# Routed FFN: the high activations times both halves of the second layer's weights in one product of 512 columns, the two halves of a bank added up at the end

### Which function is being tuned?

```python
def _L1_ffn_ref(inputs, Wg, bg, Wt, bt, W1, b1, W2, b2):
    x = inputs.reshape(-1, inputs.shape[-1])            # 4096 x 256
    gate = softmax(x @ Wg + bg, axis=-1)                # 8 experts
    thr = sigmoid(x @ Wt + bt) * 0.125
    w = (gate - thr) * (gate - thr >= 0)
    w = w / where(sum(w) == 0, 1, sum(w))
    h = gelu(einsum('td,edf->etf', x, W1) + b1[:, None, :])   # 8 x 4096 x 1024
    eo = einsum('etf,efd->etd', h, W2) + b2[:, None, :]       # 8 x 4096 x 256
    return einsum('te,etd->td', w, eo).reshape(inputs.shape)
...
x = x + _L1_ffn_ref(_layernorm(x), L1_ffn_Wg, ...)
```

### Which lines change?

The high and low parts of the weights, two tensors before, become one tensor `WS`, so that a slice of both halves is one operand of 2 x 256 columns. In `down`, `hS_hi` times both halves of the second layer's weights is one matmul of 512 columns over a whole bank; `hS_lo` times the high half goes into the bank's first 256 columns. A step of `down` has 8 matmuls in place of 12. At the end of a chunk VectorE makes 8 operations of 256 columns in place of 4, in the order of the diff: first halves of tiles 0 and 1, second halves of 0 and 1, then the same of 2 and 3. A bank is free (`acc`) after the operation on its second half. The first halves of tiles 0 to 2 no longer wait for the end of the whole step but for their own tile (`sum`); the second half of a tile waits for its first half. GpSimd's two memsets at the start use its own chain semaphore in place of `pad`.

```diff
-    W = {x: sb(f"W_{x}", [P, 2, NP * PW], F32R) for x in ("hi", "lo")}
+    WS = sb("WS", [P, 2, 2, NP * PW], F32R)
+    W = {"hi": WS[:, 0], "lo": WS[:, 1]}
...
+    def w2_both(u, f):
+        return WS[:, :, u, KD * FF1 + f * D:KD * FF1 + (f + 1) * D]
...
-                dve.wait_ge(s["mm2"], (n + 1) * F1)
-                for t in range(c * TC, (c + 1) * TC):
-                    dve.scalar_tensor_tensor(tile(t), bank[t % TC][:, 0:D], wt[:, e, t:t + 1], tile(t),
-                                             ALU.mult, ALU.add).then_inc(s["acc"], 1)
+                for pair in ((0, 1), (2, 3)):
+                    for u in pair:
+                        t = c * TC + u
+                        if u < TC - 1:
+                            dve.wait_ge(s["sum"], n * (TC - 1) + u + 1)
+                        else:
+                            dve.wait_ge(s["mm2"], (n + 1) * F1)
+                        dve.scalar_tensor_tensor(tile(t), bank[u][:, 0:D], wt[:, e, t:t + 1], tile(t),
+                                                 ALU.mult, ALU.add).then_inc(link.sem, 1)
+                        link.n += 1
+                    for u in pair:
+                        t = c * TC + u
+                        dve.wait_ge(link.sem, link.base + link.n - 1 + u % 2)
+                        dve.scalar_tensor_tensor(tile(t), bank[u][:, D:2 * D], wt[:, e, t:t + 1], tile(t),
+                                                 ALU.mult, ALU.add).then_inc(s["acc"], 1)
...
-                    j = 0
-                    for x, y in PAIRS:
-                        i = pe.matmul(bank[t][:, 0:D], hS[x][:, m % NH, t * P:(t + 1) * P], w2(y, e % 2, f),
-                                      start=f == 0 and j == 0, stop=f == F1 - 1 and j == 2)
-                        j += 1
+                    pe.matmul(bank[t].rearrange("p (x d) -> p x d", x=2), hS["hi"][:, m % NH, t * P:(t + 1) * P],
+                              w2_both(e % 2, f), start=f == 0, stop=False)
+                    i = pe.matmul(bank[t][:, 0:D], hS["lo"][:, m % NH, t * P:(t + 1) * P], w2("hi", e % 2, f),
+                                  start=False, stop=f == F1 - 1)
+                    if f == F1 - 1 and t < TC - 1:
+                        i.then_inc(s["sum"], 1)
                 i.then_inc(s["mm2"], 1)
```

More of the change, by code:

```diff
@@ L1620, in routed_ffn @@
     PAIRS = (("hi", "hi"), ("hi", "lo"), ("lo", "hi"))
-    s = {n: k.sem(f"e_{n}") for n in ("small stat rstd pad wg z zt zhi zlo gps gt gtt lk routed rexp b2 biased "
-                                      "whi wlo mm1 h hs mm2 acc dve pool").split()}
+    s = {n: k.sem(f"e_{n}") for n in ("small stat rstd wg z zt zhi zlo gps gt gtt lk routed rexp b2 biased "
+                                      "whi wlo mm1 h hs mm2 sum acc dve pool").split()}
     s_raw = [k.sem(f"e_raw{i}") for i in range(NS)]
@@ L1655, in _ @@
                          allow_slow_non_contiguous=True).then_inc(s["small"], 16)
-            sp.wait_ge(s["pad"], 2)
+            sp.wait_ge(s["pool"], 2)
             sp.dma_start(bg[0:NE, :], a["L1_ffn_bg"].rearrange("(p c) -> p c", c=1),
@@ L1676, in _ @@
             link = Link(pool, s["pool"])
-            pool.memset(Wg[:, :, NE + 1:NL], 0.0).then_inc(s["pad"], 1)
-            pool.memset(bg[:], 0.0).then_inc(s["pad"], 1)
+            link(pool.memset(Wg[:, :, NE + 1:NL], 0.0))
+            link(pool.memset(bg[:], 0.0))
             for b in range(B):
@@ L1767, in _ @@
             dve.wait_ge(s["small"], 5 * 16)
-            dve.wait_ge(s["pad"], 2)
+            dve.wait_ge(s["pool"], 2)
             link(dve.tensor_copy(WgS["hi"][:], Wg[:]))
```

### What does the profiler show before the change?

The page is one execution under the profiler, slowest core; times in us unless marked ns, Lnnn a source line. Parts: engine busy times, 40 slices in busy tenths (PEclk is TensorE's granted clock), DMA queues, the critical chain, the costliest instruction groups (busy, mean ns, idle before and its releaser), DMA issues. The chain is left out here.

```text
span 3032.1 us, 41857 instructions
## 1 busy us (share of the span) xinstructions
PE 2659.9 (88%) x14756; PEld 2112.7 (70%) x14756; DVE 1568.7 (52%) x3071; ACT 1425.6 (47%) x2472; POOL 684.7 (23%) x526
## 2 busy tenths in 40 slices
PE   4797896987956558999959999999999999999999
PEld 3565665665642335555448899999999999999998
DVE  5746547447469855555475544434434434444433
ACT  3474574664736412333235554444444444444444
POOL 4673755746820222222120000000000000000000
PEclk7698797896978758999979999999999999999999
DMA  2000000000000000000020000000000000000000
GB/s 81 1 1 2 1 1 2 1 2 0 1 29 0 0 16 1 1 0 0 0 60 11 11 11 11 15 11 13 13 11 15 11 11 15 11 11 8 8 22 29
DMA packets 38470, 34.11 MB, mean 11 GB/s; under 512 B 12876, under 2 KB 33792, under 8 KB 38144
## 3 DMA queue, kind: packets, MB, share of 16 engines
q1 hardware_dynamic: 38272, 31.53, 3.6%
HBM read 27.33 MB, written 4.19 MB: 10 GB/s over the span
## 5 line engine op out<-in xcount | busy, mean ns | idle before, releaser
L1741 DVE TENSOR_TENSOR hS_lo<-hF,hS_hi 128x512 fp32r<-128x512 f32 x512 | 354.8, 693 | 827.1 <-ACT hS_hi L1847 826.2
L1844 ACT ACTIVATE hF<-psum,b 128x512 f32<-128x512 f32 x512 | 353.1, 690 | 733.6 <-PE psum L1905 733.5
L1920 PE MATMUL psum<-W_hi,hS_lo 128*128 128x256 f32 x2048 | 579.1, 283 | 0.0
L1920 PE MATMUL psum<-W_lo,hS_hi 128*128 128x256 f32 x2048 | 578.9, 283 | 0.0
L1920 PE MATMUL psum<-W_hi,hS_hi 128*128 128x256 f32 x2048 | 578.5, 282 | 0.0
L1920 PEld LDWEIGHTS psum<-W_hi,hS_hi 128*128 128x128 f32 x2048 | 390.0, 190 | 28.1 <-issue 3.5
L1920 PEld LDWEIGHTS psum<-W_lo,hS_hi 128*128 128x128 f32 x2048 | 390.4, 191 | 18.0
L1920 PEld LDWEIGHTS psum<-W_hi,hS_lo 128*128 128x128 f32 x2048 | 390.4, 191 | 0.0
L1847 ACT ACTIVATE hS_hi<-psum,b 128x512 fp32r<-128x512 f32 x512 | 349.0, 682 | 0.0
L1905 PE MATMUL psum<-zT_hi,W_hi 128*128 128x512 f32 x1024 | 324.9, 399 | 2.5 <-DVE zT_lo L1702 2.5
L1905 PE MATMUL psum<-zT_lo,W_hi 128*128 128x512 f32 x1024 | 319.6, 393 | 0.0
(11 more groups left out here) (336 smaller groups left out, 4301.3 us busy)
## 6 DMA issues: line engine op xcount, KB each, us to landing
rawe<-in_L_ffn_W_dram SPq DMA_DIRECT2D x64, 256.0 KB, 2.7
X<-in_x_dram SPq DMA_DIRECT2D x4, 1024.0 KB, 11.2
out_dram<-X SPq DMA_DIRECT2D x8, 512.0 KB, 2.9
b<-in_L_ffn_b_dram SPq DMA_DIRECT2D x1, 1024.0 KB, 7.3
H<-in_L_ffn_w_down_dram SPq DMA_DIRECT2D x1, 704.0 KB, 6.9
H<-in_L_ffn_w_gate_dram SPq DMA_DIRECT2D x1, 640.0 KB, 4.6
H<-in_L_ffn_w_up_dram SPq DMA_DIRECT2D x1, 640.0 KB, 5.8
rWl<-in_L_xattn_Wlkv_dram SPq DMA_DIRECT2D x1, 512.0 KB
```

Of the source, the lines that this page charges most:

```text
L1741: dve.tensor_tensor(hS["lo"][:, m % NH, :], hF[:, m % 2, :], f32(hS["hi"][:, m % NH, :]), ALU.subtract).then_inc(s["hs"], 1)
L1844: act.activation(hF[:, m % 2, :], bank[4 + m % 2][:], ACT.Gelu_apprx_tanh, bias=bias)
L1920: i = pe.matmul(bank[t][:, 0:D], hS[x][:, m % NH, t * P:(t + 1) * P], w2(y, e % 2, f), start=f == 0 and j == 0, stop=f == F1 - 1 and j == 2)
```

### How long did it take before?

| | before |
|---|---|
| median of 3 executions | 3027.79 us |
| profiled execution, its own time | 3033.97 us |
| its span | 3032.1 us, 41857 instructions |
| TensorE matmuls busy | 2659.9 us (88%), 14756 |
| TensorE weight loads busy | 2112.7 us (70%) |
| VectorE busy | 1568.7 us (52%) |
| ScalarE busy | 1425.6 us (47%) |
| chain that ended last | L1920 (`down`) 24%, L1905 (`up`) 23% |
| mean granted TensorE clock | 0.916 |

### What happened to the run time?

Slower: a run takes 2.7% more time than it did.

| | before | after |
|---|---|---|
| median, 5 executions each | 3027.79 us (3020.41 to 3030.67) | 3108.72 us (3105.21 to 3115.77) |
| ratio | | 1.027 (1.0249 to 1.0291) |
| span of the profiled execution | 3032.1 us | 3106.6 us |
| first product of `up` to the end of the span | 3032.1 - 1557.1 = 1475.0 us | 3106.6 - 1550.3 = 1556.3 us |

The kernel became 81 us slower. The last row takes out the three layers ahead, which the change doesn't touch and which ended 7 us apart in the two profiled executions: the routed FFN alone grew by 81.3 us.

What follows compares the result with a forecast made beforehand. TensorE was taken to bound the routed FFN. From 3028 us, minus 13 for cheaper products, plus 93 for waits at chunk boundaries and 2 for the last adds, came about 3110 us; expected 3112 us, range 3080 to 3150 us.

Steps and rivals of the forecast that it cites:

- TensorE bounds the layer, and its wait is a pure loss: Routed FFN: TensorE's matmuls fill the stretch at clock 1.00; it has no later slack to win a stall back.
- The merged product saves little: `down`: one product of 512 columns for two of 256 saves about 0.007 us, 12 to 14 us over 512 steps.
- The adds come 0.39 us apart, waits or not: VectorE at a chunk's end: adds start 0.39 us apart, and the eight were expected at the same distance.
- bad case: Chunk's end: waits between adds break their overlap, distance 0.48 us, stall some 2.1 us a chunk, about 3150 us.
- The single-tile signals don't help behind the split: Chunk's end: new waits on single tiles don't help, since the split before the adds sets their start.
- The stall of 1.45 to 1.5 us a chunk: Next chunk's `down` waits for banks freed by eight adds: 1.45 to 1.5 us a chunk, 91 to 95 us in all.
- No wait in the kernel before, with a slack falling to 0.15 us: Kernel before, chunk's end: banks come free 0.24 us, falling to about 0.15 us, before `down` reaches them; no wait.
- Which release sets the stall: Chunk's end: stall summed over banks, about 0.55 us before bank 0, some 0.8 before bank 2, plus remainders at 1 and 3.
- 63 boundaries alike: Routed FFN: the same stall counted at all 63 chunk boundaries, 91 to 95 us together.
- The other side, about 3015 us if the adds were hidden: Chunk's end: first halves' adds ahead of the split or otherwise hidden, `down` never waits, 3015 us; chance of faster 0.05.

### Why was the prediction right, and where its terms were off?

The forecast was 3112 us (3080 to 3150), slower; measured were 3108.72 us. **The main cause: at each end of a chunk VectorE frees the four banks with eight adds in place of four, these stand behind a split in its order and so start 0.70 us after `up` began, and TensorE, which was never idle here, waits for the last of them: the step takes 4.43 us instead of 2.785 us.** With the merged product kept and the same eight adds moved ahead of the split, the kernel took 3012.8 us; with the eight adds kept and the merged product undone, 3119.75 us; with the merged product and only four adds, 3011.12 us, against 3024.34 us for the kernel before on that chip.

- **TensorE bounds the layer, and its wait is a pure loss.** Right. In 700 us of the layer its listed idle time went from 0 to 32 us at a granted clock of 1.00 both times, and the layer became 81.3 us longer.
- **The merged product saves little.** Right in sign, too small. The forecast took 0.007 us for each and 12 to 14 us in all, from a single boundary. A step away from a chunk's end took 2.785 us after and 2.82 us before, 0.035 us less, or 0.009 us for each of 4 products, which over 512 steps is 18 us. Reading one interval of 1.44 us to two digits was too coarse; a length over several steps gives the better number. The Trainium skill, page "TensorE: Matmul & The Clock Gate", section "Back-to-back issue gap", puts the distance of two isolated matmuls at full clock at N / 2.4 ns plus 2.5 ns; an estimate from it is 216 ns for 512 columns, 109 ns for 256, and a saving of one fixed part of 2.5 ns by a merge. The trace agrees that a product of 512 columns costs almost what two of 256 do, but the distances measured are longer, 231 and 119 ns, and so is the saving, 9 ns.
- **The adds come 0.39 us apart, waits or not.** Right for the waits that are there. Eight with a wait before each went from 2386.58 to 2389.80, which with 0.476 us for one add is (3.22 - 0.476) / 7 = 0.392 us apart; four without waits between them were 0.391 us apart. The forecast's bad case, that the waits would stretch this to 0.48 us and the kernel to 3150 us, did not come. The wait of a second half is for the add two places before it, which by then has ended 0.3 us ago (2 x 0.392 - 0.476); what a wait for the add directly before would cost, no run shows. The Trainium skill, page "VectorE: DVE Perf Modes", section "The TRN2 errata", gives an operation from PSUM to SBUF 120 cycles and one for each element at 0.96 GHz, an estimate of 376 / 0.96 = 392 ns for 256 elements; the trace agrees for the distance between two starts, while the duration it lists for one add is 476 ns. The Trainium skill, same page, section "The DRAIN you can't avoid", says that eight copies took as long with a semaphore after each as with one after the last only; here every add signals in every kernel, so no run here shows that.
- **The single-tile signals don't help behind the split.** Right: the adds start 0.70 us after `up`, 0.68 us before the change.
- **The stall of 1.45 to 1.5 us a chunk.** The mechanism was right, the size too small: 4.43 - 2.785 = 1.645 us (the forecast's own release times, followed bank by bank, add up to 1.44 us, a little under what it wrote). The term that was mis-sized is the hand-over of the last bank. The forecast let bank 3's products start as the eighth add ends and take 0.35 us, after which the next `up` starts. It starts 0.51 us after that add's end (2390.31 - 2389.80), 0.16 us later than forecast; the rest is that the adds start and end a few hundredths of a us later and TensorE's other steps are shorter.
- **No wait in the kernel before, with a slack falling to 0.15 us.** Not quite. There too the next `up` started 0.51 us after the last add's end (2400.18 - 2399.67), and the step took 2.84 us where the others took 2.82 us. The 0.15 us between the end of the add and TensorE's arrival at the bank was not spare: the hand-over takes as long. So the fourth add already just bound the step, and the four more counted in full: 4 x 0.39 = 1.57 us, with adds that start 0.02 us later, are the 1.59 us by which this step grew (4.43 - 2.84).
- **Which release sets the stall.** The forecast added up what is left at each bank; that sum comes to the last bank's release alone. With all four first halves ahead of all second halves, which frees bank 0 two adds later and bank 3 no later, the kernel took 3107.25 us and the step again 4.43 us.
- **63 boundaries alike.** Nearly. In the seven other experts a chunk went from 22.58 to 23.91 us, 1.33 us more. In the first expert, where TensorE also makes the routing, it went from 25.38 to 26.22 us, 0.84 us more: there four small products of the routing stand between `down` and `up` at a chunk's end and take 0.34 us, so that the adds start only 0.27 us after `up` and TensorE has less to wait. 56 x 1.33 + 7 x 0.84 + 1.6 (the last adds) is 82 us, against the 81.3 us by which the layer grew.
- **The sum came out well because two errors cancel, which is luck.** The forecast had 95 us of waits, the last adds included, less 13 us of gain. Measured are 81.3 us in the layer, so with a gain of 18 us the waits are about 99 us.
- **The other side, about 3015 us if the adds were hidden.** It didn't happen in the changed kernel. It did with the adds moved ahead of the split: 3012.8 us. The mechanism of that rival was right. Its price fits too, but not term by term: the merge gained more than it had, and a wait of 0.17 us (2.95 - 2.785) at a chunk's end was left where it had none.

### What carries over to other kernels?

When a merge on the bottleneck engine adds work at the point where buffers are released, work out the time of the last release against the time at which the bottleneck wants that buffer; count the hand-over in that time. Here the fourth add ended 0.15 us before TensorE reached its bank, which was no slack at all, and four more adds of 0.39 us lengthened the step by 1.59 us, more than five times the 0.28 us that the merge gains in a chunk. Then look at what stands ahead of the release in the helping engine's order: VectorE was half idle, and moving the same adds ahead of one 0.69 us split won the whole loss back. Signals on single tiles are worth something only if the waiting engine is free to act on them: behind the split the adds started 0.70 us after `up`, ahead of it 0.78 us before. No run took these signals away alone, so what they are worth by themselves is not shown.

### What did the runs show of the hardware?

- A wait in TensorE's rows understates its cost. The two waits at a chunk's end are listed as 0.57 and 0.54 us, 1.11 together, and 65.8 us in all; the step grew by 1.645 us. Durations of pipelined matmuls overlap the next one's start (a product of 512 columns lasts 0.40 us and the next starts after 0.23 us), so the first part of an idle stretch is hidden, and the product behind a wait holds the next one longer: 0.31 and 0.34 us (2387.99 to 2388.30, 2389.47 to 2389.81) in place of 0.23 us. Distances between starts that lie outside the wait give the true cost.
- From the end of a chunk's last add to the start of the next `up` took 0.50 to 0.51 us in the kernel before, in the changed one and in all four variants of it. Bank 3's products take 0.35 us of that at their usual pace (0.36 us where there are three), which leaves about 0.15 us, an estimate, for the hand-over from VectorE to TensorE. The start listed for a product doesn't show it by itself: it came 0.15 us after the add's end at bank 0, 0.06 us at bank 2 and 0.12 us at bank 3.
- With the merged product and only four adds a chunk, a faster TensorE met the same four adds and lost some 0.08 us a chunk. The kernel with the eight adds moved ahead of the split waits at this point as well (a step of 2.95 us against 2.785 us).
